# Causal attention scores in two 64-row tiles of the array, and the products with the values two units at a time

### What is the reference?

```python
H, Hkv, dh = 32, 8, 16; G = H // Hkv          # 4 query heads share one key head
Q = apply_rope((X @ Wq).reshape(Bs, Ts, H, dh))
K = apply_rope((X @ Wk).reshape(Bs, Ts, Hkv, dh))
V = (X @ Wv).reshape(Bs, Ts, Hkv, dh)
scores = jnp.einsum('bkgtd,bksd->bkgts', Qh, Kh) / jnp.sqrt(jnp.float32(dh))
scores = jnp.where(causal[None, None, None], scores, -jnp.inf)
attn = jax.nn.softmax(scores, axis=-1)
out = jnp.einsum('bkgts,bksd->bkgtd', attn, Vh)
```

### What was edited?

The stacks of queries are split in two: heads 0 and 2 on rows 0 to 63, heads 1 and 3 on rows 64 to 127. Each half holds 48 rows (three of the four products of parts; low times low is left out) and two rows of shift; the keys are there twice. Maxima and scores are issued as one matmul on the lower and one on the upper rows in turn. The mask is added by two matmuls of 64 rows per bank. The maxima and the transposes share a ring of three banks. Four buffers hold probabilities, and the products with the values are issued for two units one after the other, after every second unit. Each stack is loaded by six transfers for the keys (four before) and six for each half of the queries (four before).

```diff
-STACK = 4 * DH
-SHIFT_ROW = 96
+TILE = 64
+SHIFT_ROW = 3 * DH
...
+            nc.vector.tensor_copy(r.unit_r[:], r.unit[:]).then_inc(s["idr"], 1)
+            nc.vector.tensor_copy(r.mask_lo[:], r.mask[:, 0:1].broadcast_to([P, G, P])).then_inc(s["idr"], 1)
+            nc.vector.tensor_copy(r.mask_hi[:], r.mask[:, 1:2, TILE:P].broadcast_to([P, G, TILE])).then_inc(s["idr"], 1)
...
+def pad_stack(nc, k_stack, padded):
+
+    for j in range(2):
+        nc.gpsimd.memset(f32(k_stack[TILE * j + TILE // 2:TILE * (j + 1)]), 1.0).then_inc(padded, 1)
...
 def load_q_stack(sp, r, stack, b, kv, tc, loaded):
 
-    for j, half in enumerate((0, 0, 1, 1)):
-        sp.dma_start(f32(stack[DH * j:DH * j + DH, :, tc * CH:(tc + 1) * CH]),
-                     r.qk_dram[half, bass.ds(kv * (G * DH), G * DH), bass.ds(b * T + tc * CH, CH)].rearrange(
-                         "(h c) t -> c h t", c=DH)).then_inc(loaded, 16)
+    for j in range(2):
+        for part, half in enumerate((0, 0, 1)):
+            row = TILE * j + DH * part
+            sp.dma_start(f32(stack[row:row + DH, :, tc * CH:(tc + 1) * CH]),
+                         r.qk_dram[half, bass.ds(kv * (G * DH), G * DH), bass.ds(b * T + tc * CH, CH)].rearrange(
+                             "(p j c) t -> j c p t", j=2, c=DH)[j]).then_inc(loaded, 16)
 
 
 def load_k_stack(sp, r, stack, b, kv, loaded):
 
-    for j, half in enumerate((0, 1, 0, 1)):
-        sp.dma_start(f32(stack[DH * j:DH * j + DH, :]),
-                     r.qk_dram[half, bass.ds(D + kv * DH, DH), bass.ds(b * T, T)]).then_inc(loaded, 16)
+    for j in range(2):
+        for part, half in enumerate((0, 1, 0)):
+            row = TILE * j + DH * part
+            sp.dma_start(f32(stack[row:row + DH, :]),
+                         r.qk_dram[half, bass.ds(D + kv * DH, DH), bass.ds(b * T, T)]).then_inc(loaded, 16)
...
+def max_pairs():
+
+    early, late = [], [((0, 0), (CH // P, 1))]
+    for tb in range(1, TB):
         for sc in range(tb * P // CH + 1):
             w = min((tb + 1) * P - sc * CH, CH)
-            heads = 4 if w <= CH // 4 else 2 if w <= CH // 2 else 1
-            out += [(tb, sc, h, heads, w) for h in range(0, G, heads)]
-    return sorted(out, key=lambda m: m[0] >= CH // P)
+            if w == P:
+                continue
+            heads = [(0, 1)] if w <= CH // 2 else [(0,), (1,)]
+            (early if tb < CH // P else late).extend((tb, sc, hps, w) for hps in heads)
+    return early, late
...
+    BANKS = 3
+    PROBS = 4
...
+    def beside(g, u):
+
+        if u < TAIL:
+            later, first, last = 1, share(u) + HEAD, share(u + 1) + HEAD
+        else:
+            later, first, last = 2, share(u) - share(TAIL), share(u + 1) - share(TAIL)
+        if isinstance(g, int) and g + later >= NG:
+            return []
+        return [("pair", later, p) for p in range(first, last)]
...
+    def turns(g, u):
+
+        out = []
+        if u == TURN_O1 and not (isinstance(g, int) and g == 0):
+            out.append(("turn_o", -1, 1))
+        if u == TURN_SHIFT and not (isinstance(g, int) and g + 1 >= NG):
+            out.append(("turn_shift", 1, 0))
+        if u == TURN_O0:
+            out.append(("turn_o", 0, 0))
+        return out
...
+        qs = [r.q_stack0] + [sb_(f"q_stack{i}", [P, 2, T], F32R) for i in range(1, NBUF)]
+        ks = [r.k_stack0] + [sb_(f"k_stack{i}", [P, T], F32R) for i in range(1, NBUF)]
...
+        m_ps = [ctx.enter_context(nc.psum_tensor(f"m_ps{i}", [P, CH], F32)) for i in range(BANKS)]
...
-                    if not (isinstance(g, int) and g == 0 and u < 3):
-                        act.wait_ge(s["pv_done"], NU * g + u - 2)
+                    if not (isinstance(g, int) and g == 0 and u < PROBS):
+                        act.wait_ge(s["pv_done"], NU * g + u - PROBS + 1)
...
+            def max_pair(slot, bank, p):
+                pair = PAIRS[p]
+                for j in range(2):
+                    src = m_ps[(bank + j) % BANKS]
+                    if len(pair) == 2:
+                        out, wide = negmax[:, :, j, :, 0], src[:].rearrange("p (c h s) -> p c h s", c=2, h=2)
+                    else:
+                        tb, sc, hps, w = pair
+                        out = negmax[:, sc, j, hps[0]:hps[-1] + 1, tb - sc * (CH // P)]
+                        wide = src[:, 0:len(hps) * w].rearrange("p (h s) -> p h s", h=len(hps))
+                    dve.wait_ge(s["filled"], slot + j + 1)
+                    nc.vector.tensor_reduce(out, wide, AX.X, ALU.max, negate=True).then_inc(s["drained"], 1)
...
+            def max_pair(slot, bank, g, k, par, p):
+                pair = PAIRS[p]
                 loads = k if par == 0 else k + 1
-                if m == 0 and not (isinstance(g, int) and g == 0):
-                    pe.wait_ge(k_in[par], 64 * loads)
-                    pe.wait_ge(q0_in[par], 64 * loads)
-                if m == M_LATE and not (isinstance(g, int) and g == 0):
-                    pe.wait_ge(q1_in[par], 64 * loads)
-                if not (isinstance(g, int) and g == 0 and m < 2):
-                    pe.wait_ge(s["m_read"], NM * g + m - 1)
-                diag = tb * P - sc * CH
-                bank = m_ps[m % 2]
-                for j in range(heads):
-                    last = nc.tensor.matmul(bank[:, j * w:(j + 1) * w], qs[par][0:SHIFT_ROW, h + j, tb * P:(tb + 1) * P],
-                                            ks[par][0:SHIFT_ROW, sc * CH:sc * CH + w], start=(j == 0),
-                                            stop=(diag >= CH and j == heads - 1), skip_group_check=True)
+                if p == 0 and not (isinstance(g, int) and g == 0):
+                    pe.wait_ge(k_in[par], 96 * loads)
+                    pe.wait_ge(q0_in[par], 96 * loads)
+                if p == M_LATE and not (isinstance(g, int) and g == 0):
+                    pe.wait_ge(q1_in[par], 96 * loads)
+                if len(pair) == 2:
+                    parts = [(tb, sc, hp, P) for tb, sc in pair for hp in range(2)]
+                    diag, masks = 0, 4
+                else:
+                    tb, sc, hps, w = pair
+                    parts = [(tb, sc, hp, w) for hp in hps]
+                    diag, masks = tb * P - sc * CH, len(hps)
+                last = [None, None]
+                for i, (tb, sc, hp, w) in enumerate(parts):
+                    for j in range(2):
+                        if i == 0 and not (isinstance(slot, int) and slot + j < BANKS):
+                            pe.wait_ge(s["drained"], slot + j - BANKS + 1)
+                        last[j] = nc.tensor.matmul(
+                            m_ps[(bank + j) % BANKS][:, i * w:(i + 1) * w],
+                            qs[par][TILE * j:TILE * j + SHIFT_ROW, hp, tb * P:(tb + 1) * P],
+                            ks[par][TILE * j:TILE * j + SHIFT_ROW, sc * CH:sc * CH + w], start=(i == 0),
+                            stop=(diag >= CH and i == len(parts) - 1), skip_group_check=True)
                 if diag < CH:
-                    last = nc.tensor.matmul(bank[:, 0:heads * w].rearrange("p (h s) -> p h s", h=heads)[:, :, diag:diag + P],
-                                            r.ident_r[:], r.mask_r[:, 0:heads], start=False, stop=True,
-                                            skip_group_check=True)
-                last.then_inc(s["m_scored"], 1)
+                    for half, mask in enumerate((r.mask_lo, r.mask_hi)):
+                        for j in range(2):
+                            rows = slice(TILE * j, TILE * (j + 1))
+                            out = m_ps[(bank + j) % BANKS][:, 0:len(parts) * w].rearrange("p (h s) -> p h s", h=masks)
+                            last[j] = nc.tensor.matmul(out[:, :, diag + TILE * half:diag + P], r.unit_r[rows, half],
+                                                       mask[rows, 0:masks], start=False, stop=(half == 1),
+                                                       skip_group_check=True)
+                for j in range(2):
+                    last[j].then_inc(s["filled"], 1)
 
             def scores(g, u, hp, par):
                 tc, sb, off = width(u)
                 if not (isinstance(g, int) and g == 0 and u == 0):
                     pe.wait_ge(s["exped"], 2 * NU * g + 2 * u + hp - 1)
                 for j in range(2):
-                    h = 2 * hp + j
-                    last = nc.tensor.matmul(s_ps[hp][:, j, off:], ks[par][:, sb * P:(sb + 1) * P],
-                                            qs[par][:, h, tc * CH + off:(tc + 1) * CH], start=True, stop=True)
+                    rows = slice(TILE * j, TILE * j + ROWS)
+                    last = nc.tensor.matmul(s_ps[hp][:, j, off:], ks[par][rows, sb * P:(sb + 1) * P],
+                                            qs[par][rows, hp, tc * CH + off:(tc + 1) * CH], start=True, stop=True)
                 last.then_inc(s["scored"], 1)
...
                 for u in range(NU):
```

(176 more changed lines are left out.)

99 lines of the change are left out of this document (43 added, 56 removed).

### What does the profiler show before the change?

The page is one execution under the profiler, slowest core; times in us unless marked ns, Lnnn a source line. Parts: engine busy times, 40 slices in busy tenths (PEclk is TensorE's granted clock), DMA queues, the critical chain, the costliest instruction groups (busy, mean ns, idle before and its releaser), DMA issues. The chain is left out here.

```text
span 1390.8 us, 22542 instructions
## 1 busy us (share of the span) xinstructions
PE 1219.1 (88%) x7226; PEld 890.5 (64%) x7226; DVE 844.3 (61%) x1410; ACT 563.7 (41%) x830; POOL 444.8 (32%) x543
## 2 busy tenths in 40 slices
PE   2799969999999999999999978968888689989797
PEld 1588855655555555555555347767777578878685
DVE  2566647677777777777776038736633056666477
ACT  1222210355555555555555733333433155555311
POOL 3343340011111111111111123111235367877563
PEclk9899975799999999999999979978989789999899
DMA  9022371021212111212220000030000178998645
GB/s 246 31 76 75 99 146 22 17 40 36 40 33 38 36 38 38 39 39 39 39 39 1 2 25 1 0 131 1 1 1 1 27 248 295 328 297 300 230 134 192
DMA packets 93598, 118.81 MB, mean 85 GB/s; under 512 B 28339, under 2 KB 53683, under 8 KB 93542
## 3 DMA queue, kind: packets, MB, share of 16 engines
q1 hardware_dynamic: 82694, 91.20, 23.7%
q0 software_dynamic: 8544, 24.67, 5.9%
q10 hardware_dynamic: 2304, 2.23, 0.6%
HBM read 82.35 MB, written 35.18 MB: 85 GB/s over the span
## 5 line engine op out<-in xcount | busy, mean ns | idle before, releaser
L637 DVE TENSOR_REDUCE negmax<-m_ps 128x1 f32<-128x512 f32 (+3 forms) x608 | 387.3, 661 | 147.4 <-PE m_ps L714 68.9
L617 ACT ACTIVATE probs<-s_ps 128x1024 f32<-128x1024 f32 (+3 forms) x384 | 301.3, 811 | 301.7 <-PE s_ps L729 298.5
L714 PE MATMUL m_ps<-k_stack,q_stack 96*128 96x512 f32 (+3 forms) x768 | 277.7, 415 | 20.2 <-PEq L79 7.7
L594 POOL TENSOR_SCALAR_AFFINE_SELECT probs<-probs 128x512 f32<-128x512 f32 x128 | 81.2, 635 | 518.0 <-ACT probs L617 518.0
L714 PEld LDWEIGHTS m_ps<-k_stack,q_stack 96*128 96x128 f32 x768 | 143.0, 204 | 154.2 <-DVE negmax L637 132.8
L729 PE MATMUL s_ps<-q_stack,k_stack 98*128 98x512 f32 (+3 forms) x768 | 216.4, 367 | 0.9 <-ACT probs L617 0.8
L743 PE MATMUL o_ps<-probs,v_cur 128*32 128x512 f32 (+3 forms) x1536 | 165.6, 503 | 14.6 <-ACT o_sb L604 12.7
L729 PEld LDWEIGHTS s_ps<-q_stack,k_stack 98*128 98x128 f32 x768 | 127.9, 193 | 60.5 <-ACT probs L617 38.0
L1372 PE MATMUL bo_ps<-vb,gate 128*128 128x128 f32 x576 | 93.2, 304 | 19.7 <-POOL gate L1149 12.3
L1372 PEld LDWEIGHTS bo_ps<-vb,gate 128*128 128x128 f32 x576 | 84.5, 214 | 31.0 <-issue 14.0
L718 PE MATMUL m_ps<-mask_r,ident_r 128*128 128x128 f32 (+2 forms) x352 | 94.9, 270 | 0.0
(11 more groups left out here) (260 smaller groups left out, 2309.2 us busy)
## 6 DMA issues: line engine op xcount, KB each, us to landing
AN<-in_ew_dram SPq DMA_DIRECT2D x93, 256.0 KB, 4.1
q_stack<-qk_turned SPq DMA_DIRECT2D x128, 128.0 KB, 4.1
slot_y<-y_out SPq DMA_DIRECT2D x31, 512.0 KB, 5.7
qk_turned<-qkT_h SPq DMA_DIRECT2D x16, 320.0 KB, 2.6
qk_turned<-qkT_l SPq DMA_DIRECT2D x16, 320.0 KB, 3.1
Y<-in_X_dram SPq DMA_DIRECT2D x4, 1024.0 KB, 12.3
k_stack<-qk_turned SPq DMA_DIRECT2D x64, 64.0 KB, 2.2
x_rows<-AN SPq DMA_DIRECT2D x1, 4096.0 KB, 12.9
```

The costliest lines, as they stand in the source:

```text
L594: nc.gpsimd.affine_select(out=blk, in_=blk, compare_op=ALU.is_ge, fill=0.0, base=0, pattern=[[0, G], [1, P]], channel_multiplier=-1).then_ ...
L617: nc.scalar.activation(probs[u % 3][:, 2 * hp:2 * hp + 2, off:], s_ps[hp][:, :, off:], ACT.Exp).then_inc(s["exped"], 1)
L637: nc.vector.tensor_reduce(negmax[:, sc, h:h + heads, tb], m_ps[m % 2][:, 0:heads * w].rearrange("p (h s) -> p h s", h=heads), AX.X, ALU.ma ...
L714: last = nc.tensor.matmul(bank[:, j * w:(j + 1) * w], qs[par][0:SHIFT_ROW, h + j, tb * P:(tb + 1) * P], ks[par][0:SHIFT_ROW, sc * CH:sc * ...
```

### How long did it take before?

| what | value |
|---|---|
| time, median of 3 (lowest to highest) | 1387.93 us (1386.13 to 1394.5) |
| profiled execution, its own time | 1392.66 us |
| its span | 1390.8 us |
| granted TensorE clock, mean of the span | 0.929 |
| busy, share of the span: PE, PEld | 88%, 64% |
| DVE, ACT, POOL | 61%, 41%, 32% |

### What was predicted before the run?

PE's order of work was taken to bound a group, with DVE's 25.7 us as floor. Fourteen groups save 66 us, the last two 8, first maxima 3, six loads cost 3 to 5: 1388 - 73, 1315 us, between 1268 and 1375.

### Faster or slower?

Run time went up by 5.9%.

| | before | changed |
|---|---|---|
| time, median (lowest to highest) | 1389.73 us (1386.13 to 1394.5) | 1475.04 us (1462.26 to 1478.38) |
| ratio, 95% interval | | 1.059 (1.0537 to 1.0644) |
| span of the profiled execution | 1390.8 us | 1473.6 us |
| granted clock, mean of the span | 0.929 | 0.813 |
| first maxima to first scores | 194 to 253 us | 182 to 234 us |

The first maxima start 12 us sooner, their part is 6 us shorter, and the groups take 102 us longer: together 84 us, against 83 us between the spans. Everything is lost in the groups: 87 us up to their last maxima (760 us before, 828 us now) and 15 us in the last two groups, which have no maxima left to make.

A forecast was written before the change was run, and what follows sets the result against it.

The forecast's parts named there:

- 48 array steps fewer, since two matmuls on half the rows run side by side: In each group on PE: 70 pairs replace 48 + 22 + 48 matmuls; at about 0.2 us a step, some 9.6 us saved.
- A group falls to 30 us, close above VectorE's 25.7: Groups with maxima: from 34.8 to 30 us, 4.7 us saved each, 66 us over fourteen groups.
- The wait term: In each group: 4 to 5 us put on top of DVE's 25.7 us, as PE and DVE wait for each other.
- PE falls to about 25 us a group and keeps its full clock; half clock is a rival at 11%, with a group of 47 us and a kernel of 1570 us: Attention groups: PE about 25 us, level with DVE; rival: clock stays half throughout; slower by over 1% had chance 0.11.
- The sum: Whole kernel: savings in groups, last two groups and first maxima, less the loads' cost: 1388 - 73, about 1315 us.
- Two units of products in a row starve VectorE: In the groups: two units of products with the values, about 1.7 us, starve DVE for part of it.
- Six loads more cost 3 to 5 us: Loading of the stacks: six more loads and their issue cost 3 to 5 us.
- 3 us less: First maxima, at half clock: 3 us saved, since DVE is already busy 76% there.
- The last two groups get 8 us shorter: Last two groups, 51 us without maxima: half of 48 score steps of 0.2 us each go, ACT's 35.4 us stay; 8 saved.

### Why was the prediction wrong?

**The main cause.** In two half-height tiles, with the products with the values bunched by two units, TensorE has stretches of some 6 us with only short paired matmuls and waits for VectorE. In or right after such stretches the granted clock fell from 2.4 to 1.2 GHz in 24 of the 38 falls, and the groups run at a mean clock of 0.70 instead of 0.98. A group takes 41.2 us instead of 34.9. What proves the clock is the run in which each score matmul was issued twice: with 768 matmuls more the changed kernel took 1395 us instead of 1475, at a clock of 0.92 in the groups. Neither the tiles nor the bunching does it alone: with every matmul at full height the bunched kernel took 1402 us at 0.96 in the groups, and with the tiles kept, issuing the products after every unit again gave 1347 us, at 0.86. That the thin stretches are what brings the clock down is what these runs point to, and it is not the whole rule: 7 of the 16 that began at full clock passed without a fall.

**"48 array steps fewer, since two matmuls on half the rows run side by side": right.** In the changed kernel 52 score matmuls of 521 ns keep PE busy 12.1 us. A step was put at 0.2 us: leaving out the 22 steps of masks saved 68 us in 16 groups, 0.19 us a step, though at a clock that moved too. With tiles and the products after every unit the kernel took 1347 us, 3.0% below the kernel before; between the profiled executions, 42 us apart, 27 us were gained in the groups, 11 ahead of all attention and 6 in the first maxima, and some 1 us lost behind.

**"A group falls to 30 us, close above VectorE's 25.7": too low even at full clock.** The 25.7 us are what VectorE works in a group, and 4 to 5 us of waits were put on top. I cut 565 us of the groups into windows of 2.5 us and took those wholly at one clock. VectorE is busy 77% in the 155 us at full clock and 47% in the 255 us at half. VectorE's 25.7 us a group at 77% are 33 us. This is an estimate, as the two kinds of windows hold different parts of a group; in the kernel before, at 73%, the same working gives 35 us, which is what a group took. With the products after every unit VectorE is busy 80% in such windows, 32 us a group. The wait term was to be 4 to 5 us and is 7, so 3 us a group were mis-sized, 42 us over 14 groups.

**"PE falls to about 25 us a group and keeps its full clock; half clock is a rival at 11%, with a group of 47 us and a kernel of 1570 us": this is the step that failed.** The sum took every group at the clock of the kernel before, 1.00 from 400 to 500 us, and it was 0.70. The mechanism was named and was seen to hold before the first scores (0.50 for 60 us, with PE over 90% busy). It was given too small a chance, and only as all or nothing. (Its price also doesn't add up: 14 groups of 47 instead of 34.8 us are 171 us, which gives 1559.) The clock switched many times: 155 us of the 565 us looked at were wholly at full clock and 255 us wholly at half. What was missed is that taking passes from a PE that also waits for VectorE leaves thin stretches, and that the clock may not hold through them. The busy row hid it: PE was 95% busy at a clock of 0.63 as it had been 96% at 1.00.

**"Two units of products in a row starve VectorE": a small part.** With full-height matmuls the same order, banks and buffers cost 10 us in all (1402 against 1392 us), and 22 us in the groups, at a clock of 0.96; the changed kernel lost 102 us there. So the waits of that order explain about a fifth. The rest of its harm goes with the clock: the densest work comes in lumps and leaves thin stretches between.

**"Six loads more cost 3 to 5 us": they cost nothing ahead of the first maxima.** These start at 182 us instead of 194, but that gain was made long before the loads. From the first transpose of the projections to the first maxima both kernels take 142 us (51.8 to 194.3 and 40.0 to 182.0 us). Some 7 of the 12 us are luck in the timing of the start. Before and after, VectorE's and GpSimd's work near 20 us:

```profile
18.59 6.65 POOL L160 TENSOR_TENSOR wqkv_l<-wqkv_raw,wqkv_h 128x3072 fp32r<-128x3072 f32 x1 [2.87 <-ACT wqkv_h L149]
18.91 6.36 DVE L166 TENSOR_TENSOR we<-coeffs_all,scales_all 128x16 f32<-128x16 f32 x1 [17.97 <-DMA a_raw<-in_A_dram]
...
17.83 0.18 DVE L169 TENSOR_TENSOR we<-coeffs_all,scales_all 128x16 f32<-128x16 f32 x1 [16.89 <-DMA a_raw<-in_A_dram]
20.41 6.67 POOL L163 TENSOR_TENSOR wqkv_l<-wqkv_raw,wqkv_h 128x3072 fp32r<-128x3072 f32 x1 [2.87 <-ACT wqkv_h L152]
```

A VectorE operation on 128x16 elements that began 0.3 us behind the long one on GpSimd took 6.36 us and ended with it; begun ahead of it, it took 0.18 us. Another 3.5 us are the filling of the old query stack with zeros on GpSimd, which the new stacks don't need: with full-height matmuls and the same loads VectorE's operation took 6.57 us again, the filling was gone, and the first maxima started at 190 us. The first maxima themselves take 52 us instead of 58, where 3 us less had been forecast.

**"The last two groups get 8 us shorter": they got 15 us longer.** They make no maxima, so VectorE is all but idle, and from the last maxima to the last product they take 66 us instead of 51, at a clock of 0.61 instead of 0.93.

**The sum.** 12 us and 6 us are gained ahead of the groups, and 102 us lost in them, the 15 us of the last two included. Had a group kept full clock at 33 us, the groups would have taken about 530 us and the kernel about 1345 us, in the range that I gave; by this estimate the clock is worth some 130 us.

**What stays open.** What exactly the chip counts was not settled: the extra work ahead of the maxima also moved a wait and made the kernel slower (1523 us at 0.849, 1631 us at 0.799 with full-height matmuls). Leaving the mask matmuls out saved 68 us and did not lower the clock. So the amount of work alone does not decide the clock, and what does stays open. Why TensorE sits idle for about 3 us every three groups in the run with products after every unit, ahead of three of its nine falls, stays open too.

### What carries over to other kernels?

Before TensorE work is halved in a stage where another engine is close behind, ask what holds the clock up there; a busy share can't tell, but the granted clock by windows and the length of an unchanged matmul can. Spread the densest matmuls evenly between the thin ones: with half-height tiles that one line of order was worth 128 us. If the clock is suspected, issue a matmul twice into the same bank without moving any wait: where that makes the kernel faster and the granted clock rises, the clock is the cause. A short idle time can be dear: about 3 us without work were followed by 23 to 27 us at half clock. And before a gain is put down to a change, look where it was made: 7 of the 12 us ahead of the attention came from one small operation that no longer ran beside a long one.

### What did the runs show of the hardware?

- Two matmuls on rows 0 to 63 and 64 to 127 run side by side with 48 or 50 rows in use, their weight loads too (104 loads of 265 ns in 14.5 us).
- Added matmuls made a kernel 80 us faster (1475 to 1395 us).
- The granted clock changed within a group, up and down, at an unchanged program: 1.00 at 322 us, 0.50 at 323 us, 1.00 again at 334 us.
- Full-height matmuls put between half-height pairs showed 125 idle times of about 0.3 us in 400 us ahead of the pairs' weight loads.
- A VectorE operation of 0.18 us took 6.36 us when it began right behind a GpSimd operation of 6.65 us, and ended with it.
